# A routed expert kernel: TensorE reads its block offsets and experts into registers in groups instead of all at once

## The chip, the cores and the metric

The kernel runs on one core of a Trainium2 chip. The metric is the device time of one execution in microseconds; lower is better. Before the change the median of three runs is 82.59 us (82.55 to 82.73).

## What is computed

The input `x` has 2 x 512 tokens of 128 numbers. A router picks two of eight experts for each token, every expert is a net of three layers (128 to 256 to 256 to 128), and the two results, weighted by the router, are added to `x`:

```python
gate = xn @ wg_W + wg_b + (genre_embed @ gg_W + gg_b)
gate_w = softmax(gate)
topk_w, topk_i = top_k(gate_w, 2)
cw = sum(one_hot(topk_i, E) * topk_w[..., None], axis=-2)
h1 = relu(einsum('bsh,ehm->bsem', x, W1) + b1)
h2 = relu(einsum('bsem,emn->bsen', h1, W2) + b2)
out_e = einsum('bsen,enh->bseh', h2, W3) + b3
x = x + einsum('bseh,bse->bsh', out_e, cw)
```

Here `xn` is `x` after an RMS norm. The reference computes all eight experts for all tokens; the kernel computes only the two that were picked.

## The kernel before

The 2048 pairs of token and expert are sorted by expert and cut into `NB` = 23 blocks of 128 rows, so that each block belongs to one expert. Which expert a block has and at which sorted row it starts is known only while the kernel runs. VectorE writes these as two rows of integers in on-chip memory: `expert_i` (L613, semaphore `expert_done`) and `start_i` (L616, `start_done`). An engine that needs them reads them into its registers with `load_registers` (L301 to L305; in the profile the instruction is `TENSOR_LOAD` on L304). Such a load is done by the engine's sequencer, the part that takes the engine's instructions in order and hands them to its queue.

Four engines read the table. SyncE reads 4 experts, starts the weights of block 1 and reads the other 19 (L322 to L329). ScalarE reads all 23 experts at once (L474). VectorE reads 8 and then, in its loop over blocks, groups of four, the last of three (L662, L716). TensorE reads all 23 offsets and then all 23 experts (L805, L807), behind the matmuls that keep `x` in the accumulators (`hold_x`, L797) and ahead of the first block.

The sorted tokens come as 16 gathers of 128 rows, issued one after the other by GpSimd (L421, semaphores `xg_in[k]`). SyncE loads the weights of layers 1 and 2 of each block; for the first blocks the next load is issued when a gather has landed (L332, then L325 and L326).

TensorE's work on the blocks is a software pipeline. `turn(k)` waits for gather k (L810) and for the copy of the transpose before it (L812) and transposes the gathered rows (L813). `layer1(j)` waits for the weights of block j and for the copied transposes (L817), takes the offset register of block j (L820) and runs 4 matmuls (L822). `layer2(j)` runs 8 matmuls (L830) when ScalarE has made `h1`. `layer3(j)` waits for VectorE to have read the result before it, takes the expert register of block j (L847, and twice L850 for the address of the weights) and runs 4 matmuls (L850). After a start written out by hand, with `place_rows` (L837) in it, the loop runs over i = 4 to 25: in each turn `turn(i)`, `layer1(i - 1)`, `layer2(i - 2)` and `layer3(i - 3)`. ScalarE applies the biases and relu (L480), VectorE copies transposes (L666) and writes the weighted result (L697), GpSimd scatters the results of 20 blocks to memory (L427). The last three blocks are added by matmuls with `late_oh` (L858), 48 of them at the end.

Of the kernel before, what the change touches and what calls it, by code (L numbers as in the profile page):

```python
# [15 lines left out]
def build_moe_residual(nc, x, weights, params, cols, out):  # L16
# [18 lines left out]
    NB = C * T // P + E - 1  # L35
# [18 lines left out]
    with ctx:  # L54
        def sb(name, shape, dt=F32):
            return ctx.enter_context(nc.sbuf_tensor(name, shape, dt))
# [54 lines left out]
        expert_i = sb("expert_i", [1, NBP], I32)  # L111
        start_i = sb("start_i", [1, NBP], I32)
# [188 lines left out]
        def load_registers(engine, table, first, n, name):  # L301

            registers = [engine.alloc_register(f"{name}{first + i}") for i in range(n)]
            engine.load(registers, table[0:1, first:first + n])  # L304
            return registers  # L305
# [436 lines left out]
        def _(pe):  # L742
# [24 lines left out]
            for t in range(TT):  # L767
                last = nc.tensor.matmul(rank_ps[:, t + 1:TT + 1, :], ones[:, :],
                                        chosen[:, t:t + 1, :].to_broadcast([P, TT - t, E]),
                                        start=False, stop=t == TT - 1)  # L770
# [31 lines left out]
            for t in range(4):  # L802
                hold_x(t)
            pe.wait_ge(start_done, 1)
            start = load_registers(pe, start_i, 0, NB, "p_start")  # L805
            pe.wait_ge(expert_done, 1)
            expert = load_registers(pe, expert_i, 0, NB, "p_expert")  # L807

            def turn(k):
                pe.wait_ge(xg_in[k], 16)  # L810
                if k >= 1:
                    pe.wait_ge(xs_done, k)  # L812
                nc.tensor.transpose(xs_ps, xg[:, k, :], ident[:, :]).then_inc(xs_mm, 1)  # L813

            def layer1(j):
                pe.wait_ge(w_in[j], 16)
                pe.wait_ge(xs_done, min(j + 1, NT))  # L817
                if j == NT - 1:
                    pe.wait_ge(pad_set, 1)
                first = pe.snap(start[j], min_val=0, max_val=C * T)  # L820
                for m in range(K):
                    last = nc.tensor.matmul(z1_ps(j, m), w1(j)[:, m, :], xs[:, bass.ds(first, P)], start=True, stop=True)  # L822
                last.then_inc(z1_full, 1)

            def layer2(j):
                for n in range(K):
                    for k in range(K):
                        if n == 0:
                            pe.wait_ge(h1_done, K * j + k + 1)
                        last = nc.tensor.matmul(z2_ps(j, n), w2(j)[:, k, n, :], h1[:, j % 2, k, :], start=k == 0, stop=k == K - 1)  # L830
                last.then_inc(z2_full, 1)
# [9 lines left out]
            def layer3(j):  # L841
                if j == 0:
                    pe.wait_ge(w3_in, 16)
                    pe.wait_ge(cw_row_done, 1)
                else:
                    pe.wait_ge(y_done, j)
                e = pe.snap(expert[j], min_val=0, max_val=E - 1)  # L847
                for k in range(K):
                    pe.wait_ge(h2_done, K * j + k + 1)
                    last = nc.tensor.matmul(y_ps, h2[:, j % 2, k, :], w3(e, k), start=k == 0, stop=k == K - 1)  # L850
                last.then_inc(y_mm, 1)
# [19 lines left out]
            layer2(1)  # L871
            layer3(0)
            for i in range(4, NB + 3):
                if i < NT:
                    turn(i)
                if i - 1 < NB:
                    layer1(i - 1)
                if i - 2 < NB:
                    layer2(i - 2)
                layer3(i - 3)  # L880
# [59 lines left out]
```

## Time and profile before

| | |
|---|---|
| median of three runs | 82.59 us |
| the profiled execution | 83.1 us |
| its span, from the first to the last instruction | 81.4 us |
| TensorE busy | 67.0 us |
| VectorE, ScalarE, GpSimd busy | 41.5, 37.0, 44.1 us |
| granted TensorE clock, mean | 0.853 |

The profile is one execution on the chip. The span is shorter than the execution's time by what lies around it. A matmul of TensorE is seen as two instructions, the load of its weights (PEld) and the matmul (PE), which overlap; a busy PE is not PE at its peak. What a sequencer does by itself (register loads, register arithmetic, waits on semaphores) is marked with a q behind the engine's name, as in PEldq, and does not count as busy.

### The profile page before, as it was taken

How to read it: one execution, taken by the hardware profiler on the slowest of the kernel's cores; microseconds unless marked ns; L12 is line 12 of the kernel's file. 1: busy time of each engine (PE TensorE's matmuls, PEld its weight loads, DVE VectorE, ACT ScalarE, POOL GpSimd, SP SyncE). 2: the span in 40 equal slices, each digit the busy share in tenths (PEclk: the TensorE clock that was granted, in tenths of full speed). 3: DMA queues.
4: the chain of work that ended last, by engine and by line, in shares of the span. 5: the costliest groups of instructions: out<-in, count | busy, mean ns of one | idle time of the engine just before them, and what ended most of it. 6: DMA issues, size and time to landing. Idle time of an engine off the chain costs nothing.

```text
span 81.4 us, 1877 instructions
## 1 busy us (share of the span) xinstructions
PE 67.0 (82%) x531; PEld 62.4 (77%) x531; DVE 41.5 (51%) x183; ACT 37.0 (45%) x114; POOL 44.1 (54%) x71
## 2 busy tenths in 40 slices
PE   4995030898279799999999999999999999969940
PEld 1295030597159599999999999999999999959930
DVE  2297978979991004353447342632256732242560
ACT  1566317300133330667666666667667767530000
POOL 5175744257777877878778544555557645400000
PEclk9999555555555556999999999999999999999999
DMA  0829999151678899889997110478797731038433
GB/s 10 264 55 313 299 386 392 41 193 50 221 237 230 235 307 342 313 288 275 242 375 289 36 64 32 110 217 192 250 288 252 219 134 42 32 69 265 181 129 129
DMA packets 8954, 16.28 MB, mean 200 GB/s; under 512 B 1328, under 2 KB 4400, under 8 KB 8944
## 3 DMA queue, kind: packets, MB, share of 16 engines
q1 hardware_dynamic: 6400, 11.80, 46.3%
q0 software_dynamic: 1152, 2.36, 9.2%
q10 hardware_dynamic: 1392, 2.00, 6.7%
q8 instruction: 4, 0.07, 0.3%
q14 instruction: 6, 0.05, 0.2%
HBM read 13.27 MB, written 2.88 MB: 199 GB/s over the span
## 4 chain that ended last, share of the span: by engine, by line
PE 74%; DVE 12%; issue 5%; DMA 3%; ACT 1%; DVEq 1%
PE bank L830 27%; PE bank L822 16%; PE bank L850 13%; PE bank L858 7%; PE bank L797 4%; DMA x_sb<-in_x 3%; PE bank L813 3%; DVE sq L525 2%; DVE ssq L530 2%; PE bank L837 2%; DVE in_r L599 2%; PE bank L793 2%; DVE where L554 1%; ACT xs L484 1%; DVE order L551 1%
## 5 line engine op out<-in xcount | busy, mean ns | idle before, releaser
L480 ACT ACTIVATE h<-bank,par_sb 128x128 f32<-128x128 f32 x92 | 28.9, 364 | 17.6 <-PE bank L830 8.7
L427 POOL DMA_INDIRECT z<-y_sb,idx_z x20 | 20.2, 1012 | 12.5 <-DVE y_sb L697 10.4
L830 PE MATMUL bank<-h,w_sb 128*128 128x128 f32 x184 | 25.8, 286 | 0.0
L830 PEld LDWEIGHTS bank<-h,w_sb 128*128 128x128 f32 x184 | 24.0, 204 | 0.0
L697 DVE SCALAR_TENSOR_TENSOR y_sb<-bank,cw_row,b_w 128x128 f32<-128x128 f32 x23 | 8.1, 351 | 22.5 <-PE bank L850 22.5
L421 POOL DMA_INDIRECT xg<-in_x,idx_g x16 | 15.7, 981 | 6.8 <-issue 4.6
L822 PE MATMUL bank<-xs,w_sb 128*128 x92 | 16.0, 300 | 1.7 <-ACT xs L484 1.7
L822 PEld LDWEIGHTS bank<-xs,w_sb 128*128 128x128 f32 x92 | 13.3, 209 | 2.9 <-issue 2.8
L850 PE MATMUL bank<-w_sb,h 128*128 x92 | 14.1, 276 | 0.7 <-DVE y_sb L697 0.7
L850 PEld LDWEIGHTS bank<-w_sb,h 128*128 128x128 f32 x92 | 12.1, 192 | 0.9 <-issue 0.9
L691 DVE TENSOR_SCALAR b_w<-b_bc,cw_row 128x128 f32 x23 | 6.6, 286 | 0.0
L813 PE MATMUL bank<-ident,xg 128*128 128x128 f32 x16 | 5.0, 313 | 1.2 <-issue 1.2
L858 PE MATMUL bank<-y_sb,late_oh 128*128 128x128 f32 x48 | 5.5, 275 | 0.0
L858 PEld LDWEIGHTS bank<-y_sb,late_oh 128*128 128x128 f32 x48 | 5.4, 192 | 0.0
L484 ACT ACTIVATE xs<-bank 128x128 f32<-128x128 f32 x3 | 0.8, 277 | 9.6 <-PE bank L813 9.6
L666 DVE COPY xs<-bank 128x128 f32<-128x128 f32 x13 | 3.7, 285 | 1.0 <-issue 0.9
L797 PE MATMUL bank<-ident,xT 128*128 128x128 f32 x16 | 3.8, 430 | 0.0
L813 PEld LDWEIGHTS bank<-ident,xg 128*128 128x128 f32 x16 | 2.6, 162 | 1.4 <-issue 1.4
L797 PEld LDWEIGHTS bank<-ident,xT 128*128 128x128 f32 x16 | 3.5, 330 | 0.0
L669 DVE TENSOR_REDUCE idx_f<-bank 128x23 f32<-128x46 f32 x1 | 0.2, 206 | 6.0 <-PE bank L837 6.0
L745 PE MATMUL bank<-warm 128*128 128x512 f16 x5 | 2.3, 629 | 1.1 <-DVE warm L516 1.1
L766 PE MATMUL bank<-chosen,before 128*128 128x72 f16 x1 | 0.2, 240 | 3.6 <-DVE chosen L563 3.6
(126 smaller groups left out, 61.7 us busy)
## 6 DMA issues: line engine op xcount, KB each, us to landing
w_sb<-in_weights SPq DMA_DIRECT2D x23, 384.0 KB, 4.2
w_sb<-in_weights SPq DMA_DIRECT2D x1, 1024.0 KB, 7.4
z<-blank ACTq DMA_DIRECT2D x1, 1024.0 KB, 7.1
b_bc<-in_params SPq DMA_DIRECT2D x1, 512.0 KB, 4.9
z_sb<-z SPq DMA_DIRECT2D x2, 256.0 KB, 3.6
z_sb<-z ACTq DMA_DIRECT2D x2, 256.0 KB, 4.1
x_sb<-in_x SPq DMA_DIRECT2D x3, 128.0 KB, 2.8
z<-y_sb,idx_z POOLq DMA_INDIRECT x20, 3.6
```

Source lines behind the costliest of these rows:

```text
L421: nc.gpsimd.indirect_dma_start(out=xg[:, k, :], out_offset=None, in_=x_flat, in_offset=bass.IndirectOffsetOnAxis(ap=idx_g[:, k:k + 1].bitc ...
L427: nc.gpsimd.indirect_dma_start(out=z, out_offset=bass.IndirectOffsetOnAxis(ap=idx_z[:, k:k + 1].bitcast(U32), axis=0), in_=y_sb[:, k, :], ...
L480: nc.scalar.activation(out_sb[:, j % 2, m, :], z_ps(j, m), ACT.Relu, bias=columns_of(e, m)).then_inc(done, 1)
L666: nc.vector.tensor_copy(xs[:, k * P:(k + 1) * P], xs_ps).then_inc(xs_done, 1)
L691: nc.vector.tensor_scalar(b3_w[:, j % 2, :], b3_bc[:, bass.ds(e, 1), :].rearrange("p o h -> p (o h)"), cw_row[:, j:j + 1], None, ALU.mult) ...
L697: nc.vector.scalar_tensor_tensor(y_sb[:, j, :], y_ps, cw_row[:, j:j + 1], b3_w[:, j % 2, :], ALU.mult, ALU.add) \
L797: nc.tensor.matmul(acc_ps(t), xT[:, t, :], ident[:, :], start=t % 4 == 0, stop=False)
L813: nc.tensor.transpose(xs_ps, xg[:, k, :], ident[:, :]).then_inc(xs_mm, 1)
L822: last = nc.tensor.matmul(z1_ps(j, m), w1(j)[:, m, :], xs[:, bass.ds(first, P)], start=True, stop=True)
L830: last = nc.tensor.matmul(z2_ps(j, n), w2(j)[:, k, n, :], h1[:, j % 2, k, :], start=k == 0, stop=k == K - 1)
L850: last = nc.tensor.matmul(y_ps, h2[:, j % 2, k, :], w3(e, k), start=k == 0, stop=k == K - 1)
L858: last = nc.tensor.matmul(acc_ps(t), late_oh[:, i, t, :], y_sb[:, NS + i, :], start=False, stop=i == LATE - 1 and t % 4 == 3)
```

## The change

TensorE reads 8 offsets and 4 experts ahead of the first block. The other 15 offsets are read in the loop over blocks, four (at last three) at the beginning of the turns i = 4, 6, 8 and 10; the other 19 experts at the beginning of the turns i = 5, 7, 9, 11 and 13. Nothing else is changed.

```diff
@@ -802,9 +802,9 @@
             for t in range(4):
                 hold_x(t)
             pe.wait_ge(start_done, 1)
-            start = load_registers(pe, start_i, 0, NB, "p_start")
+            start = load_registers(pe, start_i, 0, 8, "p_start")
             pe.wait_ge(expert_done, 1)
-            expert = load_registers(pe, expert_i, 0, NB, "p_expert")
+            expert = load_registers(pe, expert_i, 0, 4, "p_expert")
 
             def turn(k):
                 pe.wait_ge(xg_in[k], 16)
@@ -871,6 +871,10 @@
             layer2(1)
             layer3(0)
             for i in range(4, NB + 3):
+                if i % 2 == 0 and len(start) < NB:
+                    start += load_registers(pe, start_i, len(start), min(4, NB - len(start)), "p_start")
+                if i % 2 == 1 and len(expert) < NB:
+                    expert += load_registers(pe, expert_i, len(expert), min(4, NB - len(expert)), "p_expert")
                 if i < NT:
                     turn(i)
                 if i - 1 < NB:
```

## Rows read from the trace of the kernel before

**Rows 1.** The page's busy time of each engine, its share and instructions.

```profile
PE 67.0 (82%) x531; PEld 62.4 (77%) x531; DVE 41.5 (51%) x183; ACT 37.0 (45%) x114; POOL 44.1 (54%) x71
```

**Rows 2.** The chain of waits in order of time: start us, us, what.

```profile
16.49 3.61 PE bank L797 x16
20.10 1.18 issue
21.28 0.46 PE bank L813
...
23.51 0.23 PE bank L813
...
25.50 1.71 PE bank L830 x8
...
33.46 0.89 PE bank L830 x8
...
72.90 5.37 PE bank L858 x48
```

**Rows 3.** Register loads: xcount, ns min/median/max, first and last start us.

```profile
L304 PEldq TENSOR_LOAD <-start_i x1: 2298/2298/2298, 16.8 to 16.8; - x1
L304 PEldq TENSOR_LOAD <-expert_i x1: 2092/2092/2092, 19.1 to 19.1; - x1
L304 SPq TENSOR_LOAD <-expert_i x1: 507/507/507, 15.0 to 15.0; - x1
L304 DVEq TENSOR_LOAD <-expert_i x1: 837/837/837, 22.6 to 22.6; - x1
L304 DVEq TENSOR_LOAD <-expert_i x5: 348/452/837, 22.6 to 50.2; - x5
L304 DVEq TENSOR_LOAD <-expert_i x1: 827/827/827, 50.2 to 50.2; - x1
```

**Rows 4.** Gathers: first one's us to landing, SyncE behind the first two, second transpose.

```profile
xg<-in_x,idx_g POOLq DMA_INDIRECT x1, 2.8
L325 SPq FUSED_REGOPS  x1: 53/53/53, 19.8 to 19.8; - x1
L325 SPq FUSED_REGOPS  x1: 53/53/53, 21.1 to 21.1; - x1
23.09 0.23 PEld L813 LDWEIGHTS bank<-ident,xg 128*128 128x128 f32 x1
```

**Rows 5.** Stretches: us, PE busy (instructions), granted clock, DMA share, GB/s.

```profile
16.30:20.10 3.80, 3.80 (x21) 0.50 0.36 121
20.10:27.98 7.88, 5.02 (x20) 0.50 0.77 229
27.98:32.08 4.10, 4.10 (x28) 0.50 0.95 307
32.08:72.90 40.82, 40.11 (x357) 1.00 0.60 188
```

**Rows 6.** TensorE's sequencer and weight loads at i = 4, 6 and 13.

```profile
L820 PEldq FUSED_REGOPS  x1: 50/50/50, 31.9 to 31.9; - x1
32.74 0.53 PEld L822 LDWEIGHTS bank<-xs,w_sb 128*128 128x128 f32 x4
L850 PEldq FUSED_REGOPS  x2: 46/46/46, 35.3 to 35.4; - x2
L812 PEldq EVENT_SEMAPHORE  x1: 51/51/51, 35.7 to 35.7; - x1
L820 PEldq FUSED_REGOPS  x1: 50/50/50, 36.1 to 36.1; - x1
36.53 0.30 PEld L822 LDWEIGHTS bank<-xs,w_sb 128*128 128x128 f32 x2
L820 PEldq FUSED_REGOPS  x1: 50/50/50, 49.3 to 49.3; - x1
50.01 0.30 PEld L822 LDWEIGHTS bank<-xs,w_sb 128*128 128x128 f32 x2
```

## The prediction

> **What bounds the kernel now.** I read the page's busy times first, then the chain of waits in order of time, then the register loads, and last the instructions of TensorE's sequencer. TensorE is the engine with the most work, 67.0 of 81.4 us, and the chain of waits lies on it from 16.49 us on but for a few copies and the last stores [rows 1, 2]. In that chain the reader is to see one hole that no engine fills: the last of the 16 matmuls that hold x (L797) ends at 20.10 us, and for 1.18 us nothing happens that the profile can name ("issue") before the first transpose of a gathered block (L813) [rows 2]. The register loads name it. TensorE's sequencer reads 23 offsets in 2.298 us from 16.8 us and 23 experts in 2.092 us from 19.1 us, so it is free only at 21.2 us [rows 3]; the transpose starts at 21.28. The loads ran while the queued L797 matmuls went on, so a load stops the sequencer and not the array: it costs only what sticks out behind the queue. The gather that the transpose needs was issued at 17.0 and landed 2.8 us later, and SyncE, which waits for the same landing, went on at 19.8 us [rows 4]. So the registers came last at this wait, 1.4 us after the data.
>
> From the transpose on everything hangs on TensorE: matmul behind matmul, down to the 48 of L858 that end at 72.90 + 5.37 = 78.28 us [rows 2].
>
> **The change, part by part.**
>
> *The head.* The 23 + 23 registers become 8 + 4. The nearest rows are VectorE's 8 in 0.837 us and the groups of four, 0.348 us the shortest on VectorE, 0.507 on SyncE [rows 3]. From 16.8 us that makes 16.8 + 0.84 + 0.51 = 18.1 us; even at TensorE's own 100 ns a register (2298 / 23) it is 18.0 us. The sequencer then waits for the gather (19.8) and the array for the end of L797 (20.10). What is late next is these two, nearly together. A transpose that follows a matmul directly adds 0.23 us to the chain (the one at 23.51), one that starts on an idle array 0.46 [rows 2]: its end comes at 20.10 + 0.23 = 20.33, or at 19.8 + 0.03 + 0.46 = 20.29, instead of 21.74. **Gain: 1.4 us.** The head has much room: its loads could take 1.7 us longer before they were last again.
>
> *What the 1.4 us meets.* Of the gathers the second has the least room: it landed at 21.1, and its transpose's weight load, at 23.09 now, would want it at 21.7 [rows 4], so it does not come to be the wait. The copies on ScalarE and VectorE follow the transposes and move with them. So the whole chain moves, and with it scatters, last reads of z and stores, which all follow TensorE.
>
> *The clock.* Up to 32.08 us the granted clock is half (1.2 GHz), after that full (2.4 GHz) [rows 5]: eight L830 matmuls take 1.71 us at 25.50 and 0.89 at 33.46 [rows 2]. Before it rose the array had worked without a gap for 4.10 us, from 27.98 on; in the 7.88 us before that it was busy 5.02 with a hole at each early transpose [rows 5]. In the new kernel the same unbroken stretch begins at 26.6. I take it that the rise follows the work and comes at 30.7, so that all 1.4 us stay. If it stays at 32.08, 1.4 us of work that ran at full clock runs at half: 1.4 x (1 - 0.89 / 1.71) = 0.67 us are given back.
>
> *The loop.* Nine loads are added between the blocks: offsets ahead of i = 4, 6, 8 and 10 (4, 4, 4, 3), experts ahead of i = 5, 7, 9, 11 and 13 (4, 4, 4, 4, 3), some 9 x 0.45 = 4.1 us of sequencer time. Behind each of them stand the wait of the next transpose (L812), that of layer 1 (L817), its offset (L820) and its weight loads; the loads themselves wait for nothing. What hides them is the sequencer's lead. At i = 13 the offset is read at 49.3 and the first layer-1 weights load at 50.01: 50.01 - 49.3 - 0.10 (issue) = 0.6 us of lead. At i = 4 it is 32.74 - 31.9 - 0.10 = 0.8. At i = 6 only 36.53 - 36.1 - 0.10 = 0.35, but there L812 first waits 0.17 us for VectorE's copy (two L850 reads at 35.3 and 35.4, L812 not before 35.7), and the load falls into that wait: 0.5 in all [rows 6]. So worked out for all ten i from 4 to 13, of which these three stand, a load is hidden up to 0.5 to 0.8 us. Of VectorE's five loads the first has 8 registers (0.837 us) and the last 3 (0.827); the three of four registers lie between 0.348 and the median, 0.452, and SyncE's took 0.507 [rows 3]. Bounds: 0 if all are like these four, and if each took 0.827 the parts that stick out, 0.04 + 0.26 + 0.29 + 4 x 0.2 at i = 4 to 9 and 13 and none at 10 and 11, where L812 waits or the lead is larger, sum to 1.4 us. I take 0, since four of these five small groups lie below or at the smallest lead, and keep 1.4 for the range. A load cannot gain anything there.
>
> The Trainium skill ("Runtime: NRT & Kernel Launch", Instruction fetch mechanics) speaks against the change: it gives about 200 ns a register for such loads, even in bulk. The rows here say 2298 / 23 = 100 and 348 / 4 = 87 ns. By the page's figure a group of four would take 0.8 us and the loop would give back about 1.0 us; I go by the rows.
>
> **Sum.** Head 1.4, clock 0, loop 0: 81.4 - 1.4 = 80.0 us of span, with the 1.7 us around it 81.7 against the profiled execution's 83.1. The runs without a profile have a median of 82.59, 0.5 below it, so **81.2 us**.
>
> **The rivals.**
> - *The rise of the clock stays where it is* (32.08 us): gain 1.4 - 0.67 = 0.7, 81.9 us. For it: the stretch from 16.30 to 20.10 us was 3.80 us without a gap and raised nothing, so work alone does not set the instant [rows 5]. Against it: the rise does come at the end of the first longer unbroken stretch, and that stretch moves. The Trainium skill ("TensorE: Matmul & The Clock Gate", Part 1) says that the chip judges activity on a beat that runs freely and does not start with the kernel; by that the rise can come earlier or later from one execution to the next, and over many the gain is the 1.4 us again. One profile cannot show it.
> - *The clock rises earlier still.* The new unbroken stretch begins at 26.6; at most all of the 4.1 us behind it run at full clock, 4.1 x 0.48 = 2.0 us more: 79.2 us. Half of that is 80.2. Nothing in the rows asks for it.
> - *Loads stick out of the loop*, each as long as the longest row: 1.4 - 1.4 = 0, 82.6 us; at 0.65 us each (0.1 at five of them) 81.7. Against it: four small groups of five were shorter.
> - *Slower: the first group holds the clock down.* The load ahead of i = 4 falls into the stretch that precedes the rise. If it takes more than the 0.8 us of lead there, the array has a gap at 31.2, just when it should have been busy, and the rise would come only after another 4.1 us of unbroken work, at 35.4 instead of 30.7. Price: 4.7 x 0.48 = 2.2 us, less the 1.4 won: 0.8 us slower, 83.4. It decides from a load of 0.8 us on; the longest row of a small group is 0.827, and at half clock that would leave a gap of 0.03.
> - *The change does not do what it says*: the transpose waits for something else that came just before the registers. The gather's landing at 19.8 excludes all but a few tenths.
>
> **How the numbers follow.** Forecast (rise moves, loads hidden) 0.52; rise stays 0.20; rise earlier 0.08; loads stick out 0.10 (half of it within no change, half faster); slower 0.07; change without effect 0.03. A measurement of this kernel can tell about 0.2%, 0.17 us. Faster: 0.52 + 0.20 + 0.08 + 0.05 = 0.85. Same: 0.05 + 0.03 = 0.08. Slower: 0.07. The range from 80.4 to 82.2 us holds the forecast with 0.3 us to each side, the rise that stays, loads that stick out by up to 1.0 us and the smaller half of an earlier rise; it leaves out the larger half of that, the slower case, no change and the worse half of the loads, 0.04 + 0.07 + 0.03 + 0.05 = 0.19. The forecast's own range is 80.9 to 81.5.
>
> **What would show it.** In the chain of the changed kernel the 1.18 us of issue is gone and the first L813 starts within 0.2 us of the gather's landing, at 19.9 to 20.1. TensorE's loads ahead of it are about 0.84 and 0.5 us long and end near 18.1. The nine loads in the loop take 0.35 to 0.5 us each, and no L813 or L822 of i = 4 to 13 has idle time before it. The granted clock rises near 30.7. The prediction is wrong if the clock rises at 32 or later, if the loads in the loop take 0.6 us or more so that TensorE shows idle time at each, or if the first transpose still starts near 21.

## The result and the profile after

Beside four executions of the kernel before (median 82.66 us, 82.55 to 82.75) the change took 83.62, 82.56, 79.91 and 79.55 us: a median of 81.23, the predicted 81.2. But none of the four lies within 1 us of that number. The ratio to the kernel before is 0.9654, 95% interval 0.9618 to 0.969, or 79.8 us, below the predicted range. It is made from the lower executions of each kernel; a later comparison, on another chip, gave 0.9779 [0.9549, 1.001].

What splits the executions is TensorE's granted clock, whose mean is on record for each. In 44 executions of the kernel before and 18 of the change, all from these comparisons and those below:

| mean granted clock | before | the change |
|---|---|---|
| 0.84 to 0.87 | 18: 82.65 to 83.3 us | 8: 82.28 to 84.11, median 83.3 |
| 0.93 to 0.94 and 0.99 to 1.00 | 15: 84.08 to 84.39 | 10: 78.28 to 81.45, median 79.8 |
| 0.90 to 0.91 | 3: 80.09 to 80.48 | none |
| 0.97 to 0.98 | 8: 81.31 to 81.56 | none |

In the first row the change wins nothing. In the second it takes some 4.4 us less, three times the forecast. The mean clock is in part an outcome of the execution, though (an early rise makes it higher), so a row need not hold the same course for both kernels. Over all executions of the table the means are 82.92 and 81.25 us, a gain of 1.7. The profiled execution is of the first row: 83.62 us, span 81.9, mean clock 0.854, against 83.1, 81.4 and 0.853 before. Its busy times and its chain of waits (start us, us, what) answer [rows 1, 2]:

```profile
PE 67.4 (82%) x531; PEld 62.7 (77%) x531; DVE 41.7 (51%) x183; ACT 36.9 (45%) x114; POOL 44.2 (54%) x71
```

```profile
16.48 3.61 PE bank L797 x16
20.10 0.23 PE bank L813
...
24.12 1.71 PE bank L830 x8
...
32.53 0.89 PE bank L830 x8
...
72.15 5.37 PE bank L858 x48
```

The 1.18 us of issue are gone: the first transpose stands directly behind L797. TensorE ends at 72.15 + 5.37 = 77.52 us, 0.76 before the kernel before (78.28, [rows 2]), and yet the span is 0.5 us longer. The loads and what they wait for (min/median/max ns, first and last start us) answer [rows 3, 4]:

```profile
L304 PEldq TENSOR_LOAD <-start_i x1: 777/777/777, 16.8 to 16.8; - x1
L304 PEldq TENSOR_LOAD <-expert_i x1: 342/342/342, 17.6 to 17.6; - x1
L325 SPq FUSED_REGOPS  x1: 53/53/53, 19.7 to 19.7; - x1
L813 PE MATMUL bank<-ident,xg x1: 422/422/422, 19.9 to 19.9; 128*128 128x128 f32 x1
...
L304 PEldq TENSOR_LOAD <-start_i x1: 780/780/780, 42.3 to 42.3; - x1
L304 PEldq TENSOR_LOAD <-expert_i x1: 783/783/783, 48.2 to 48.2; - x1
```

And the stretches, as in [rows 5] (us, TensorE busy, weight loads, the other engines, granted clock, DMA share, GB/s): the clock still rises late, at 31.67 us instead of 32.08, though the work between 20.10 and 27.98 us has grown from 5.02 to 6.16 us.

```profile
20.10:27.98 7.88, 6.16 (x27) 5.10 (x27) 4.69 (x20) 2.49 (x10) 6.05 (x7) 0.50 0.71 229
27.98:31.67 3.69, 3.69 (x27) 3.69 (x25) 0.83 (x4) 0.83 (x3) 2.78 (x4) 0.50 0.99 311
31.67:72.15 40.48, 39.86 (x353) 39.40 (x352) 17.92 (x64) 26.22 (x84) 24.66 (x25) 1.00 0.59 192
```

### The profile page after: what moved, and what is told of

Its sections match the earlier page's. It is cut to its first block, busy times and chain, and to the rows that moved or that the text cites. A ratio compares the mean times of both kernels' runs of the same rounds, so it can differ in the third digit from the quotient of the medians.

```text
span 81.9 us, 1886 instructions
## 1 busy us (share of the span) xinstructions
PE 67.4 (82%) x531; PEld 62.7 (77%) x531; DVE 41.7 (51%) x183; ACT 36.9 (45%) x114; POOL 44.2 (54%) x71
## 4 chain that ended last, share of the span: by engine, by line
PE 74%; DVE 12%; DMA 3%; issue 3%; ACT 1%; DVEq 1%
PE bank L830 27%; PE bank L822 16%; PE bank L850 13%; PE bank L858 7%; PE bank L797 4%; DMA x_sb<-in_x 3%; PE bank L813 3%; DVE ssq L530 2%; DVE sq L525 2%; PE bank L837 2%; DVE in_r L599 2%; PE bank L793 2%; DVE where L554 1%; ACT xs L484 1%; DVE order L551 1%
## 5 line engine op out<-in xcount | busy, mean ns | idle before, releaser
L830 PE MATMUL bank<-h,w_sb 128*128 128x128 f32 x184 | 26.0, 288 | 0.0
L830 PEld LDWEIGHTS bank<-h,w_sb 128*128 128x128 f32 x184 | 24.1, 204 | 0.0
L697 DVE SCALAR_TENSOR_TENSOR y_sb<-bank,cw_row,b_w 128x128 f32<-128x128 f32 x23 | 8.1, 351 | 23.2 <-PE bank L850 23.2
L822 PE MATMUL bank<-xs,w_sb 128*128 x92 | 16.0, 301 | 1.7 <-ACT xs L484 1.7
L822 PEld LDWEIGHTS bank<-xs,w_sb 128*128 128x128 f32 x92 | 13.3, 209 | 3.1 <-issue 2.9
L858 PE MATMUL bank<-y_sb,late_oh 128*128 128x128 f32 x48 | 5.5, 275 | 0.0
L858 PEld LDWEIGHTS bank<-y_sb,late_oh 128*128 128x128 f32 x48 | 5.4, 192 | 0.0
L813 PE MATMUL bank<-ident,xg 128*128 128x128 f32 x16 | 5.0, 313 | 0.0
L797 PE MATMUL bank<-ident,xT 128*128 128x128 f32 x16 | 3.8, 430 | 0.0
L797 PEld LDWEIGHTS bank<-ident,xT 128*128 128x128 f32 x16 | 3.5, 330 | 0.0
L745 PE MATMUL bank<-warm 128*128 128x512 f16 x5 | 2.3, 629 | 1.1 <-DVE warm L516 1.1
L660 DVE TENSOR_SCALAR at_r<-iota_r,row_r 128x128 f16<-128x128 f16 x16 | 3.0, 298 | 0.0
```

The lines of the kernel that those rows point to most:

```text
L697: nc.vector.scalar_tensor_tensor(y_sb[:, j, :], y_ps, cw_row[:, j:j + 1], b3_w[:, j % 2, :], ALU.mult, ALU.add) \
L797: nc.tensor.matmul(acc_ps(t), xT[:, t, :], ident[:, :], start=t % 4 == 0, stop=False)
L858: last = nc.tensor.matmul(acc_ps(t), late_oh[:, i, t, :], y_sb[:, NS + i, :], start=False, stop=i == LATE - 1 and t % 4 == 3)
```

## The experiments

Questions: why do some executions of the change take some 4 us less than others, where the head can give 1.4? Where does the gain go in the others? Theory: the hole at 20.1 us kept the clock low, and without it the clock can rise some ten microseconds earlier (whether it does so by that path is taken up behind the run hole_kept). Rival: there is only the head's gain, and the low executions are a spread that both kernels have. The first four kernels ran on one chip, beside a median of 83.04 us for the kernel before.

**The change again (a_again).** No edit.

> The changed kernel once more, unaltered. Theory 1 (the state of TensorE's clock is a matter of the execution, and the change has no part in it): executions fall again into two groups, near 79.7 us with the clock at full for the whole span and near 82.5 to 83.6 us with the clock at half from about 8 to 32 us. Rival (the 82.5 to 83.6 us were a disturbance of one job): all executions lie in one group. Theory 2 (a fifth 16 KiB read of instructions on queue q8 late in the kernel delays the last stores): the profile again shows five q8 reads, the last within 3 us of the end, and the last stores take 2.4 us to land instead of 1.7.

Measured 79.46, 80.15, 84.11 and 78.28 us. This time the trace is of the second row of the table, with a span of 77.7 us. Its chain of waits:

```profile
5.43 3.21 PE bank L759 x16
...
17.51 3.59 PE bank L797 x16
21.10 0.13 PE bank L813
...
21.78 0.71 PE bank L822 x4
...
23.86 0.89 PE bank L830 x8
...
69.27 5.37 PE bank L858 x48
```

Full speed is there with the first blocks: L830 takes 0.89 us at 23.86, where the other trace has 1.71 at 24.12. The granted clock's record rises at 20.94, which is 0.16 us before the last of the L797 matmuls ends (17.51 + 3.59 = 21.10) and so ahead of the place where the hole would have been. All else in this execution begins later (L797 at 17.51 instead of 16.48, since the gate's matmuls, L759, ran slowly: 3.21 us for 16), and still TensorE ends 77.52 - 74.64 = 2.9 us earlier. Between these two traces of one kernel the clock decides, not the 1.4 us, which both have. One caution on reading: the profile of this trace shows a clock of 1.00 from the start, for lack of an earlier record, while L797 takes the 3.6 us that it takes at half clock in [rows 2]. A mean of 1.00 therefore says that no fall was recorded, not that the clock was full throughout.

**The kernel before again (b_again).** No edit.

> The kernel before, unaltered, run as a kernel of its own, so that its clock and span are seen in each execution. Theory 1 (the state of the clock is a matter of the execution): some executions have the clock at full all the time and take about 79.9 + 1.4 = 81.3 us or less, the others 82.5 to 83.1. Rival (the change brings the full clock about): every execution of this kernel has the clock at half from 8 to 32 us and takes 82.5 to 83.1 us. Theory 2: four q8 reads, none in the last 10 us.

Measured 82.65, 81.51, 82.76 and 80.09 us. The trace has the hole and the late rise (31.63 us) and ends its chain like this:

```profile
20.00 1.17 issue
21.18 0.46 PE bank L813
...
72.43 5.37 PE bank L858 x48
```

With nearly the same rise (31.63 and 31.67), it stands against the change's first trace step by step. The change is ahead by 21.18 + 0.46 - 20.10 - 0.23 = 1.3 us at the first transpose, by 0.65 behind the rise (L822 at 32.74 and 32.09), and by 72.43 - 72.15 = 0.28 at the start of L858. So 0.65 us went to the rise that stayed and some 0.4 later in the loop.

**The loads in the loop alone (loop_only).** The kernel before with its full head, and the nine loads of the change, which read the same registers a second time.

```diff
+            reread = [8, 4]
             for i in range(4, NB + 3):
+                if i % 2 == 0 and reread[0] < NB:
+                    n = min(4, NB - reread[0])
+                    pe.load(start[reread[0]:reread[0] + n], start_i[0:1, reread[0]:reread[0] + n])
+                    reread[0] += n
+                ...
```

> The nine loads in the loop as in the change, but all 23 offsets and 23 experts are read at the head too, as before; the loop reads the same values into the same registers again. It has the cost of the change without its gain. Theory (the loads in the loop are hidden in the sequencer's lead; the nine more instructions bring a fifth 16 KiB read of instructions at the end, which delays the last stores): the first transpose starts at 21.3 us, TensorE ends within 0.4 us of the kernel before, the last stores land about 1 us later: 0.8 to 1.4 us slower than the kernel before in the same state of the clock, with five q8 reads. Rival 1 (the late store of the changed kernel was chance): within 0.4 us of the kernel before. Rival 2 (the loads stick out, 0.2 us each): TensorE itself ends 1 us or more later.

Measured 84.4, 83.28, 84.93 and 83.4 us, median 83.9 beside 83.04. Its chain loses time at two places, where it reads three registers (the usual turn has 0.11 and 0.45):

```profile
44.12 0.18 PE bank L813
44.30 0.64 PE bank L822 x4
...
50.07 0.12 PE bank L813
50.18 0.64 PE bank L822 x4
...
72.91 5.37 PE bank L858 x48
```

L858 begins 72.91 - 72.43 = 0.48 us later than in b_again. The two groups of three cost 0.26 and 0.20 us there; the seven groups of four and the rise, which came 0.15 us later, leave no more than 0.1.

**Another division (head14).** The change with 14 and 14 registers at the head and groups of five and four in the loop, at i = 4 to 7.

```diff
-            start = load_registers(pe, start_i, 0, 8, "p_start")
+            start = load_registers(pe, start_i, 0, 14, "p_start")
...
-            expert = load_registers(pe, expert_i, 0, 4, "p_expert")
+            expert = load_registers(pe, expert_i, 0, 14, "p_expert")
...
-                    start += load_registers(pe, start_i, len(start), min(4, NB - len(start)), "p_start")
+                    start += load_registers(pe, start_i, len(start), min(5, NB - len(start)), "p_start")
...
```

> 14 offsets and 14 experts at the head, then four groups of five and four in the loop, so four loads more than the kernel before and five fewer than the change. The head's loads end near 16.8 + 2.8 x 0.95 = 19.4 us, still ahead of the first gather at 19.7. Theory (a fifth read of instructions at the end costs about 1.1 us and comes from the number of TensorE's instructions): if the four more do not reach the block's end, four q8 reads, stores landing in 1.7 us, and about 1.1 us faster than the change in the same state of the clock; if they do, the same time as the change. Rival (the late store was chance): the same time as the change, with four q8 reads or five.

Measured 80.38, 81.0, 84.48 and 80.44 us; the record of the clock rises at 20.98, again before the last L797 ends (21.17). The five registers from index 14 took 1.27 us, and the four from index 19 1.02, three times a group of four in the change. What a load that is too long does in the loop is seen at i = 4, in the load and in the chain behind it:

```profile
L304 PEldq TENSOR_LOAD <-start_i x1: 1273/1273/1273, 27.9 to 27.9; - x1
```

```profile
28.72 0.66 issue
29.38 0.30 PE bank L813
```

**The last group filled up (aligned).** The change with groups of four throughout; the tables have a 24th entry.

```diff
-                    start += load_registers(pe, start_i, len(start), min(4, NB - len(start)), "p_start")
+                    start += load_registers(pe, start_i, len(start), min(4, NBP - len(start)), "p_start")
...
```

> The change with the last group of offsets and of experts read as four registers (the table has a 24th column that no block uses) instead of three. Theory (four registers that begin at a multiple of four are read in one piece of 0.34 us, others one by one in 0.25 us each, which is why a group of three took 0.78 us and a group of four that began at 19 took 1.0): all nine loads take 0.33 to 0.36 us, and the stalls of 0.2 us each at i = 10 to 14 of the changed kernel are gone, 0.2 to 0.4 us in all. Rival (the long loads are late ones, slowed by what else runs then): the last groups still take 0.75 us or more.

Measured 81.14, 78.85, 83.88, 79.15 and 78.99 us, median 79.15 beside 83.11 for the kernel before; ratio 0.9779 [0.9497, 1.0061]. The time alone decides nothing, but the loads do. All of the loop are now short, and at the last offset group (41.3 us) L813 keeps its 0.11 us, with 0.09 more at L822, and at the last expert group (47.1) nothing shows:

```profile
L304 PEldq TENSOR_LOAD <-expert_i x6: 333/336/345, 18.8 to 47.1; - x6
L304 PEldq TENSOR_LOAD <-start_i x5: 335/337/777, 18.0 to 41.3; - x5
```

Three registers cost 0.78 us and four cost 0.34. With the groups of head14 this fits one reading, though other lengths only roughly (by it eight registers would take 0.68, measured 0.78): four registers that begin at a multiple of four go in one piece of about 0.34 us, and others singly at about 0.25 each. Then 3 x 0.25 = 0.75 (0.78 measured), 4 x 0.25 = 1.0 from index 19 (1.02), 1.25 for five from 14 (1.27).

This trace (81.14 us) also shows a third course of the clock. It has the change's head and no hole, starts about as late as a_again (L797 at 17.72), and still runs at half speed up to some 27.1 us. No rise is on record; it is read from the matmuls:

```profile
21.33 0.23 PE bank L813
...
25.32 1.71 PE bank L830 x8
...
27.73 0.71 PE bank L822 x4
```

**The hole filled, the head left alone (hole_filled).** The kernel before with three matmuls of 512 columns behind `hold_x`, into a bank where nobody reads them.

```diff
+            def busy(n):
+                for i in range(n):
+                    nc.tensor.matmul(bank[0][:, 0:4 * P].rearrange("p (o q) -> p o q", o=4), warm[:, :],
+                                     warm[:, :].rearrange("p (o q) -> p o q", o=1).to_broadcast([P, 4, P]), start=True, stop=True)
...
             for t in range(4):
                 hold_x(t)
+            busy(3)
```

> The kernel before, all 46 registers read at the head, with three matmuls of 512 columns (results never read) queued behind the sixteen that hold x, so that TensorE's array is at work while its sequencer reads registers. Not one transpose can start earlier for it. Theory (a part of the change's gain comes from the clock: without the hole of 1.2 us at 20.1 us the unbroken work is long enough to raise the clock near 21 us in many executions, instead of near 31.7): about half of the executions rise near 21 us and take 79.5 to 81.5 us, though the first transpose still starts at 21.3 us or later. Rival (the gain comes from the earlier transposes alone, and the early rise is chance): the same times as the kernel before, 82.5 to 83.1 us in most executions.

Measured 78.81 to 80.83 us, median 80.36, beside 83.08; ratio 0.9691 [0.9617, 0.9764]. All six are below 81.0. The registers still come late, so the transpose still starts where it did for them, 4.81 us behind the first L797 (here L802; 4.79 in [rows 2]). What has changed is the speed behind it: L822 (here L828) takes 0.71 us, at full clock. But in this execution the filling did not bring the full clock about: the record rises at 20.61, and the last two L802 matmuls already run at the higher speed, before the first unread matmul (L745) starts at 20.84.

```profile
17.64 3.37 PE bank L802 x16
21.01 0.65 PE bank L745 x3
21.65 0.79 issue
22.45 0.32 PE bank L819
...
23.31 0.71 PE bank L828 x4
```

```profile
L745 PE MATMUL bank<-warm x3: 379/379/379, 20.8 to 21.3; 128*128 128x512 f16 x3
```

**The registers early, the hole left (hole_kept).** The change, with the first transpose held back until the second gather has landed.

```diff
+            pe.wait_ge(xg_in[1], 16)
             turn(0)
```

> The changed kernel with the hole put back: the first transpose waits for the second gather too, which lands 1.2 us after the first, so that TensorE is idle for about 1 us behind the matmuls that hold x, although its registers are read by 18.1 us. The loads in the loop stay. Theory (the early rise of the clock comes from there being no hole, not from what the loads do): the executions go back to those of the kernel before, 82.5 to 84.5 us, none or few below 81. Rival (fewer or shorter loads at the head change the clock's behaviour): half or more of the executions at 79.5 to 80.5 us, as with the change.

Measured 83.38, 83.14, 83.32, 85.8, 84.7 and 82.13 us, median 83.35; ratio 1.0257 [1.0012, 1.0502]. None is below 82. Those with a mean clock of 0.85 take what the kernel before takes there (83.14 to 83.38), the two at 0.93 and 1.00 take 85.8 and 84.7 where the change takes 79.8, and the one at 0.98 takes 82.13.

```profile
18.45 2.44 DMA xg<-in_x,idx_g
20.89 0.04 issue
20.94 0.49 PE bank L813
...
21.98 1.22 PE bank L822 x4
```

```profile
20.00:31.99 11.99, 9.42 (x49) 8.22 (x49) 5.59 (x25) 3.12 (x11) 9.25 (x10) 0.50 0.82 253
31.99:72.00 40.01, 39.67 (x350) 39.08 (x349) 17.67 (x64) 26.52 (x84) 24.16 (x25) 1.00 0.59 191
```

The registers are there, the hole is there, the rise stays at 31.99. With hole_filled this is the pair that counts. With the hole filled all six executions lie below the eleven of the kernel before beside them (81.42 and up), though its registers are read as late as before; with it put back none of six is below 82, where the change has 10 of 18. By these times the hole costs more than the late start behind it.

By what path is not shown. Up to the end of `hold_x` TensorE has the same matmuls in the kernel before and in the change, so a rise that comes during `hold_x` owes nothing to what stands behind it. The rises of all traces:

| rise of the clock, us | traces |
|---|---|
| 20.6 to 21.0, during `hold_x` | hole_filled, a_again, head14 |
| 21.7 to 23.2, behind unread matmuls that follow `hold_x` or the first transpose | fill_before, head16_c, head16_busy, fill_after (below) |
| 27.1 | aligned |
| 31.6 to 32.1 | the kernel before (two), loop_only, hole_kept, the change (two: its first trace and after_c) |

No trace of the change alone has a rise just behind the place of the hole. That the missing hole makes one there is therefore argued from the times; it is also possible that the clock rises during `hold_x` in both kernels and that the hole then makes it fall again.

**Both kernels with a busy start (fill_before, fill_after).** Unread matmuls, as above, also behind the gate (6) and behind the counting of ranks (4), in the kernel before and in the change.

```diff
+            busy(6)
             pe.wait_ge(chosen_done, 1)
...
+            busy(4)
             pe.wait_ge(nblk_done, 1)
```

> The kernel before with matmuls whose results are never read in three places where TensorE is idle: six behind the gate, four behind the ranks, three behind the sixteen that hold x. Theory (in the executions of 82.5 to 84 us the clock is at half up to 32 us only because TensorE is idle in these places): the clock rises by 21 us in nearly all executions, the time is 79 to 81.5 us and the executions lie within 1 us of each other. Rival (the instant of the rise is not governed by these stretches): two groups as before, and 0.3 to 0.8 us more where the matmuls delay the ranks.

> The same filling matmuls in the changed kernel; beside the run with them in the kernel before it gives the change with the clock in one state. Theory (the wait for the registers is worth 1.4 us and the loads in the loop are hidden, whatever the clock does): 1.0 to 1.5 us below the other, 78 to 79.5 us, the first transpose within 0.4 us of the first gather. Rival 1 (at full clock the sequencer's lead is too short for nine loads): 0 to 0.7 us below. Rival 2 (the change gains by the clock alone): no difference between the two.

Measured 78.83, 80.13, 83.08, 78.97, 79.32 and 78.9 us (median 79.15) with the head of before, and 81.48, 80.95, 78.77, 81.7, 79.33 and 78.93 (80.14) with the change. Both ratios to the kernel before are 0.9698, [0.9641, 0.9754] and [0.9613, 0.9784]. This was meant to give the change's worth at the same clock, and doesn't: the filling behind `hold_x` keeps the array busy past the instant at which the early registers are read, and so covers what the change does at the head. It shows that much filling doesn't make the clock certain (one execution at 83.08), and it has the one trace of the kernel before with a rise behind a filled hole. `hold_x` starts at 16.35 us as in [rows 2] (16.49), the unread matmuls run from 19.96 to 21.24, and the clock rises at 21.72 instead of 32.08 (us, TensorE busy, weight loads, the other engines, granted clock, DMA share, GB/s). It had also fallen later, at 11.48 instead of 8.18, so the filling behind the gate may have a share in it.

```profile
16.35:19.96 3.61, 3.61 (x17) 3.49 (x18) 3.23 (x15) 0.00 (x0) 2.50 (x3) 0.50 0.42 132
19.96:21.72 1.76, 1.70 (x4) 0.33 (x2) 1.76 (x5) 0.02 (x1) 1.46 (x2) 0.50 0.28 68
21.72:25.00 3.28, 2.21 (x17) 1.99 (x18) 2.94 (x17) 1.59 (x6) 2.36 (x4) 1.00 0.88 293
```

**The parts put together (head16_busy), and once more beside the change (head16_c, after_c).** 16 and 16 registers at the head, groups of four at i = 11 to 14 up to the 24th entry, and one unread matmul behind the first transpose, where the array waits for the copy.

```diff
-            start = load_registers(pe, start_i, 0, 8, "p_start")
+            start = load_registers(pe, start_i, 0, 16, "p_start")
...
             turn(0)
+            nc.tensor.matmul(bank[6][:, 0:4 * P].rearrange("p (o q) -> p o q", o=4), warm[:, :],
+                             warm[:, :].rearrange("p (o q) -> p o q", o=1).to_broadcast([P, 4, P]), start=True, stop=True)
...
+                if i in (11, 13):
+                    start += load_registers(pe, start_i, len(start), min(4, NBP - len(start)), "p_start")
+                if i in (12, 14):
+                    expert += load_registers(pe, expert_i, len(expert), min(4, NBP - len(expert)), "p_expert")
```

> A version meant to beat both: 16 offsets and 16 experts at the head (2 x 4 x 0.34 = 2.7 us, ended by 19.5 us, ahead of the first gather), the last eight of each in groups of four at i = 11 to 14, and one matmul of 512 columns whose result is never read behind the first transpose, in the 0.5 us in which TensorE waits for the copy of it. Theory (the clock rises early where the unbroken work from 16.3 us on is longer): every execution rises by 24 us, 78.0 to 80.2 us, median near 79, below the change in median and in its worst execution. Rival (the early rise is no matter of this stretch): two groups as with the change, some of the executions at 82 to 84 us.

> The changed kernel once more, beside the next one on the same chip. Theory (the hole decides how often the clock rises early): 6 of 10 executions so far were at or below 81.0 us, so of six here three or four, at 78.3 to 80.2 us, and the others at 81.2 to 84.5; the median lies anywhere from 79.5 to 82. Rival (the gain is the 1.2 to 1.4 us of the head alone and the low ones were chance): all at 81.2 to 83, none below 81.0 beyond the two in 38 that the kernel before has.

> Head of 16 and 16 registers, groups of four at i = 11 to 14, one unread matmul of 512 columns behind the first transpose. Theory: with no hole behind hold_x and no loads of three registers, all executions rise early again: 77.9 to 79.4 us, median 78.6, no spread above 80. Rival (the six low ones of the first job were a property of that chip): the same two groups as the kernel beside it, half of them above 81.

Measured on two chips: 77.91 to 79.35 us, median 78.55, beside 83.11 (ratio 0.9685 [0.9535, 0.9835]), and 77.97 to 79.72, median 78.54, beside 83.06 (0.9655 [0.9525, 0.9785]). The change beside the second took 78.83 to 83.75, median 81.86, with 3 of 8 below 81.0 (expected: half). All twelve executions are below all 22 of the kernel before beside them (80.26 and up). One trace has the start of the change's first trace, L797 at 16.4, and yet a rise at 22.27 and full speed from the second block on:

```profile
16.36 3.61 PE bank L797 x16
19.97 0.21 PE bank L813
20.18 0.43 PE bank L863
...
20.75 1.22 PE bank L822 x4
...
22.74 0.71 PE bank L822 x4
```

With this start the change alone rises at 31.67 and, in after_c, at 31.90. This kernel joins three edits, and which share each has isn't told apart. The span of this trace is 76.3 us.

## Why the prediction was wrong

**The hole and its cause: right.** The registers came last at the first transpose. With 0.777 + 0.342 us of loads (0.84 and 0.51 taken) TensorE's sequencer was free at 17.95 us (18.1) and the transpose started at 19.9, 0.2 us behind the landing (19.9 to 20.1). Against b_again the head gave 1.3 us (1.4).

**The clock: the step that failed.** It said that the rise follows the work of the last unbroken stretch and moves by 1.4 us to 30.7. It did so in no trace: the change alone rises at 31.67, 31.90 and 20.94 us, and with its last groups padded at some 27.1. The early rival, at 0.08, was bounded by the 4.1 us behind 26.6, the stretch that precedes the rise in [rows 5], and so by 2.0 us, against the 2.9 us between the ends of TensorE in the two traces; it had the place wrong by some ten microseconds. The fault lies in what was looked at, one execution. There `hold_x`, 3.80 us without a gap, raised nothing, and that was taken for what it always does; in a_again, head14 and hole_filled the clock rises before `hold_x` has ended. That the edit also closes a hole just behind `hold_x` was priced at the hole's length alone, and hole_filled and hole_kept show by their times that it stands for more. How it does so stays open.

**The spread.** Three executions within 82.55 to 82.73 us were taken to show that 0.2% can be told. The 44 executions of the kernel before in the table lie between 80.09 and 84.39, and a median of four of the change can fall, as 81.23 did, where no execution was.

**The rise that stays: right in size.** The rival's 0.67 us given back measured 0.65, in the trace where it applies. It had 0.20; by their mean clock 8 of 18 executions are of this kind, two of them with a trace. That the rise differs from one execution to the next was said beside that rival: the Trainium skill ("TensorE: Matmul & The Clock Gate", Part 1) has the chip judge activity on a beat that runs freely and doesn't start with the kernel, and the same kernel's 20.94 and 31.67 agree with a rise that differs from one execution to the next. What was drawn from it, that many executions average to the same 1.4 us, is not far off as a number (1.7 between the means), but by luck: the late executions lose 0.4 us and the others win far more than 1.4.

**The loop: too small by 0.4 us.** It was costed at 0, with a bound of 1.4; the change lost 0.65 - 0.28 = 0.37 and loop_only 0.48. The seven groups of four were as short as taken (0.33 to 0.35 us, with one of 0.46). The misread row is the last of [rows 3], VectorE's 827 ns for its group of three, which stood there as a bound: small groups were taken to be alike, and TensorE's two groups of three took 0.78. The lead of 0.5 to 0.8 us worked out from [rows 6] held: 0.34 is hidden, 0.78 sticks out by some 0.2, and head14's 1.27 by 0.66.

**Slower by the first group holding the clock down: not seen.** The load at i = 4 took 0.34 us.

**Not foreseen: the stores at the end.** In the trace with the late rise TensorE is 0.76 us ahead and the span 0.5 behind, so 1.3 us are lost behind the last matmul. A fifth read of instructions falls among the last stores, at 78.5 us. These rows are of the change, 76 to 82 us (DMA of out, the instruction queue) and SyncE's wait for the landing (us, times, mean):

```profile
q8 instruction: 1, 0.02, 1.2%
...
out<-o_sb SPq DMA_DIRECT2D x2, 128.0 KB, 2.4
```

```profile
SPq L344 <- DMA out<-o_sb: 3.0, 1, 3.0
```

The wait was 1.7 us before. loop_only and after_c show the same 2.4 us, and waits of 3.0 and 3.1, with a fifth read at the same place. The other eleven traces have no read there, landings of 1.7 to 1.8 us and waits of 1.7 or 1.8; fill_before and fill_after among them have a fifth read, but earlier, at 72.2 and 74.5 us. That the read is the cause is inferred from this coincidence; no run moves it alone. a_again, with the same instructions as the first trace, has four reads in all, so whether the fifth comes at that place is not set by the number of instructions alone; what sets it stays open. With head 1.3, rise 0.65, loop 0.4 and stores 1.3 the late executions come out at -1.3 + 0.65 + 0.4 + 1.3 = +1.05 against b_again's span of 80.9 (81.9 measured).

**What stays open.** No trace fell on an execution of the kernel before with a mean clock of 0.93 or more, or of 0.91. That the 15 executions at 84.08 to 84.39 start slowly as a_again does and then rise late is argued from the mean clock, and from hole_kept's 84.7 and 85.8, but not seen. The 8 at 81.31 to 81.56 and the 3 at 80.09 to 80.48 lie some 1.5 us and more below the first row (median 82.9); they may be early rises of the kernel before with its late head. If so, it has an early rise in 11 of 44 executions and the change in 10 of 18, and the hole decides how often or for how long, not whether.

## What to carry to other kernels

Where the profile's row of the granted clock shows half speed for a long stretch, don't price a hole in TensorE's work by its length alone: filling one of 1.2 us took the median here from 83.08 to 80.36, with the registers read as late as before. Look at every stretch of work that an edit touches, the one before the hole too, and take several executions with their mean clock before one profile is believed. Before an early rise is put down to an edit, see whether it comes before or behind the place that the edit changed. Read registers in fours from a multiple of four, padding the table if need be, and hold each group against the sequencer's lead at the place where it stands.

## What the runs showed of the hardware

- The same program raised TensorE's granted clock from 1.2 to 2.4 GHz at 20.9 us in one execution and at 31.7 us in another. Before that the two differed in the gate's matmuls (L759 at full clock in the one with the late rise, at half clock in the other) and in a start of `hold_x` 1.0 us apart; which of these, if any, goes with the early rise isn't shown.
- A register load took 0.33 to 0.35 us for most groups of four at a multiple of four (TensorE's longest 0.46, SyncE's 0.51), 0.78 to 0.89 for eight or for three on TensorE, 1.11 to 1.30 for 16, and 1.02 for four from index 19. The Trainium skill ("Runtime: NRT & Kernel Launch", Instruction fetch mechanics) has some 200 ns a register, even in bulk, for loads that it describes as coming from HBM; these come from on-chip memory, where a register read singly takes 0.25 us and one of four 85 ns.
- Instructions are read by DMA queues of their own, on queue q8 16 KiB at a time. In the three traces with such a read beside the last stores these landed in 2.4 us instead of 1.8, and the wait for the last of them was 3.0 to 3.1 instead of 1.7 to 1.8.
